# Shared experts' outputs as rounded products, with the rounding on GpSimd, in a gated attention and mixture-of-experts block

**Trace summary.** One profiled execution on the slowest core, in us unless ns is written; L12 is line 12 of the kernel. 1 busy time (PEld: TensorE's weight loads), 2 busy tenths in 40 slices (PEclk: granted clock), 3 DMA queues, 4 the chain that ended last, 5 costly groups with the idle time before them and its releaser, 6 DMA issues.

```text
span 108.7 us, 1888 instructions
## 1 busy us (share of the span) xinstructions
PE 101.1 (93%) x639; PEld 79.5 (73%) x639; DVE 79.7 (73%) x164; ACT 70.6 (65%) x113; POOL 55.9 (51%) x102
## 2 busy tenths in 40 slices
PE   6798999998899999999698999999999999999990
PEld 6676795755488478459468997666699999999870
DVE  0169886758879979979983441865899998888871
ACT  5355574795966957867794239957688667777500
POOL 7813598889888898899999287004000000000000
PEclk9999999999999999999999999999999999999999
DMA  3999999999397029724000000000499100000002
GB/s 49 317 293 246 395 421 417 404 386 334 160 287 281 12 51 387 320 35 164 0 0 6 0 0 0 3 0 9 152 342 384 55 0 0 0 0 6 0 0 84
DMA packets 4701, 16.31 MB, mean 150 GB/s; under 512 B 605, under 2 KB 1643, under 8 KB 4435
## 3 DMA queue, kind: packets, MB, share of 16 engines
q1 hardware_dynamic: 4547, 15.95, 41.6%
q10 hardware_dynamic: 144, 0.23, 1.0%
HBM read 15.93 MB, written 0.25 MB: 149 GB/s over the span
## 4 chain that ended last, share of the span: by engine, by line
PE 57%; DVE 24%; ACT 8%; issue 5%; DMA 4%; SPq 0%; ACTq 0%
PE ring L891 5%; PE ring L760 5%; PE score_ps L711 5%; PE ring L893 5%; PE ring L892 5%; DMA wkq_space<-in_wkq_dram 4%; DVE probs L1266 4%; PE attn_ps L784 4%; DVE row_sum L1259 4%; PE score_ps L922 3%; PE score_ps L925 3%; PE ring L641 3%; PE score_ps L921 3%; PE ring L682 3%; PE ring L684 2%
## 5 line engine op out<-in xcount | busy, mean ns | idle before, releaser
L1139 ACT ACTIVATE keyproj<-ring 128x896 f32<-128x896 f32 x16 | 14.7, 921 | 8.8 <-PE ring L893 8.7
L784 PEld LDWEIGHTS attn_ps<-wkq_space,mixT 128*112 128x112 f32 x128 | 14.2, 177 | 2.9 <-issue 2.2
L784 PE MATMUL attn_ps<-wkq_space,mixT 128*112 128x128 f32 x128 | 15.2, 275 | 0.4 <-issue 0.3
L891 PE MATMUL ring<-hT_hi,w_hi 128*128 128x448 f32 (+2 forms) x36 | 14.1, 393 | 0.2
L892 PE MATMUL ring<-hT_lo,w_hi 128*128 128x448 f32 (+2 forms) x36 | 12.6, 351 | 0.0
L893 PE MATMUL ring<-hT_hi,w_lo 128*128 128x448 f32 (+2 forms) x36 | 12.6, 351 | 0.0
L549 POOL TENSOR_TENSOR w_lo<-w_full,w_hi 128x256 fp32r<-128x256 f32 x16 | 11.7, 732 | 1.3
L1488 DVE TENSOR_TENSOR keyproj<-keyproj,ctx_space 128x896 f32<-128x896 f32 x11 | 12.0, 1087 | 0.0
L1007 ACT ACTIVATE square_junk<-ctx_space 128x1500 bf16<-128x1500 f32 x8 | 11.6, 1444 | 0.0
L891 PEld LDWEIGHTS ring<-hT_hi,w_hi 128*128 128x128 f32 x36 | 6.8, 188 | 1.7 <-issue 0.7
L711 PE MATMUL score_ps<-keyproj,xnT 128*64 128x448 f32 x32 | 7.8, 564 | 0.0
(11 more groups left out here) (187 smaller groups left out, 250.9 us busy)
## 6 DMA issues: line engine op xcount, KB each, us to landing
ctx_space<-in_ctx_dram SPq DMA_DIRECT2D x4, 1500.0 KB, 10.9
ctx_space<-gates_dram SPq DMA_DIRECT2D x1, 1568.0 KB, 9.6
wvo<-in_w_dram SPq DMA_DIRECT2D x3, 512.0 KB, 4.8
wvo<-in_wvo_dram SPq DMA_DIRECT2D x1, 1024.0 KB, 10.3
ctx_head<-in_w_dram SPq DMA_DIRECT2D x2, 512.0 KB, 6.8
wkq_space<-in_wkq_dram SPq DMA_DIRECT2D x1, 512.0 KB, 7.1
mixT<-in_w_dram SPq DMA_DIRECT2D x1, 512.0 KB, 11.1
ctx_head<-in_ctx_head_dram SPq DMA_DIRECT2D x1, 480.0 KB, 8.4
```

Of the source, the lines that this page charges most:

```text
L784: last = nc.tensor.matmul(attn_ps[0:ROWS, 0:D], mixT[:, s, :], M[:, s, :], start=(s == 0), stop=(s == HEADS - 1))
L891: nc.tensor.matmul(sums, hi, hT_hi[:, cols], start=True, stop=False)
L1139: nc.scalar.activation(hidden(e), ring[:, 2 * (e % 2):2 * (e % 2) + 2, 0:TOKENS], ACT.Silu).then_inc(S["hidden_ready"], 1)
```

**Timings so far.**

| what | value |
|---|---|
| time, median of 3 | 111.03 us (110.47 to 111.79) |
| profiled execution | 110.7 us, span 108.7 us |
| TensorE busy | 101.1 us, 93% |
| VectorE busy | 79.7 us, 73% |
| ScalarE busy | 70.6 us, 65% |
| GpSimd busy | 55.9 us, 51%, none after 76 us |
| granted TensorE clock | 9 tenths or more in all 40 slices |
| one fp32 output (L909 x4) in the chain that ended last | 1.50 us |
| one three-product output in it (experts 3 to 14) | 1.2 us |
| GpSimd, remainder of 120x1024 | 2.40 us |

**Reference program.**

```python
x = x + tanh(g_xattn) * cross_attention(layernorm(x), ctx)     # 448 tokens, 128 wide, causal mask
# feed-forward: 2 shared and 14 routed experts, top 2 of the router
h = layernorm(x);  xf = h
gates = softmax(xf @ router_w);  masked = top-2 of gates, divided by their sum
expert(rw, W1, W2) = silu((xf * rsqrt(mean(xf*xf) + eps) * rw) @ W1) @ W2      # 128 -> 256 -> 128
x = x + tanh(g_ffn) * (sum_e masked[:, e] * expert_e + shared_0 + shared_1)
```

**Modification.** The shared experts 0 and 1 leave the list of experts with full fp32 outputs. Their second weights are loaded into a staging tile, scaled there, and split by GpSimd into rounded values and remainders, as the routed ones are. GpSimd also rounds their silu values and forms the remainders, where it split two experts' weights before. TensorE runs the hidden products of experts 2 to 6 ahead of the output of expert 0, and the output of expert 1 behind the spreading of the gates; in the loop the hidden products now come ahead of the output. On ScalarE one more silu stands ahead of the gates' copies, and each silu comes ahead of the rounding that it followed. The squares of the context go back in place.

```diff
-WHOLE = [0, 1, 2, EXPERTS - 1]
+WHOLE = [2, EXPERTS - 1]
 PARTED = [e for e in range(EXPERTS) if e not in WHOLE]
+GATED = PARTED[SHARED:]
+SPLIT_ORDER = GATED[0:5] + PARTED[0:SHARED] + GATED[5:]
...
-AHEAD = 6
+AHEAD = 7
...
@@ SyncE
             sp.wait_ge(S["w1_scaled_ready"], 12)
+            sp.dma_start(stage_pair[:, :], A["w2_shared"].rearrange("p e c d -> p (e c d)"))\
+                .then_inc(S["w2_shared_loaded"], 16)
             second_four(1)
...
@@ GpSimd
-            pool.wait_ge(S["logits_ready"], 1)
-            split_w2(PARTED[9:11])
-            pool.wait_ge(S["gatesT_ready"], 1)
-            split_w2(PARTED[11:])
+            for e in range(SHARED):
+                pool.wait_ge(S["hidden_ready"], e + 1)
+                nc.gpsimd.tensor_copy(hidden_part(hi_slots, e), hidden(e))\
+                    .then_inc(S["shared_hi_ready"], 1)
+                pool.wait_ge(S["shared_hi_ready"], e + 1)
+                nc.gpsimd.tensor_tensor(hidden_part(lo_slots, e), hidden(e),
+                                        hidden_part(hi_slots, e).bitcast(FP32), ALU.subtract)\
+                    .then_inc(S["shared_lo_ready"], 1)
+
+            split_w2(SPLIT_ORDER[10:])
...
@@ TensorE
-            next_hidden(2)
-            output_whole(0, out_sums).then_inc(S["expert_done"], 1)
-            next_hidden(3)
-            output_whole(1, out_sums).then_inc(S["expert_done"], 1)
-            next_hidden(4)
+            for e in range(2, AHEAD):
+                next_hidden(e)
+            output_parted(0, out_sums).then_inc(S["expert_done"], 1)
             pe.wait_ge(S["x1T_ready"], 1)
             pe.wait_ge(S["gates_ready"], 1)
...
-            next_hidden(5)
+            next_hidden(AHEAD)
...
-            next_hidden(6)
+            output_parted(1, out_sums).then_inc(S["expert_done"], 1)
             output_whole(2, out_sums).then_inc(S["expert_done"], 1)
-            next_hidden(7)
             for e in range(3, EXPERTS - 1):
+                if e + AHEAD - 2 < EXPERTS:
+                    next_hidden(e + AHEAD - 2)
                 output_parted(e, out_sums).then_inc(S["expert_done"], 1)
-                if e + AHEAD - 1 < EXPERTS:
-                    next_hidden(e + AHEAD - 1)
...
@@ ScalarE
-            silu(3)
-            silu(4)
+            for e in range(3, 6):
+                silu(e)
...
-            for e in range(5, 7):
+            for e in range(6, 8):
                 silu(e)
             for e in range(3, 5):
                 round_hidden(e)
-            silu(7)
             for e in range(8, EXPERTS):
+                silu(e)
                 round_hidden(e - 3)
-                silu(e)
             for e in range(EXPERTS - 3, EXPERTS - 1):
                 round_hidden(e)
```

More of the change, by code:

```diff
@@ L168, in build @@
         mixT = sb("mixT", [P, HEADS, ROWS])
-        square_junk = sb("square_junk", [P, CTX_COLS], BF16)
+        square_junk = sb("square_junk", [P, 4 * D], BF16)
         ident = sb("ident", [P, P])
@@ L220, in second_weights @@
         def second_weights(e):
-            stage, place = second_stages[PARTED.index(e) // 4], PARTED.index(e) % 4
+            if e < SHARED:
+                stage, place = stage_pair, e
+            else:
+                stage, place = second_stages[GATED.index(e) // 4], GATED.index(e) % 4
             return stage[:, place * HIDDEN:(place + 1) * HIDDEN]
@@ L342, in build @@
             first_filled first_hi_ready first_lo_ready
+            shared_hi_ready shared_lo_ready
             squares_done guard_max_ready guard_rows_ready guard_ready
@@ L451, in second_four @@
             def second_four(n):
-                e = PARTED[4 * n] - SHARED
+                e = GATED[4 * n] - SHARED
                 sp.dma_start(second_stages[n][:, :],
@@ L464, in _ @@
                 .then_inc(S["w1_pair_loaded"], 16)
-            sp.dma_start(w2_whole[:, 0:SHARED, :, :], A["w2_shared"]).then_inc(S["w2_shared_loaded"], 16)
-            for n in (2, 3):
+            for n in range(len(WHOLE)):
                 sp.dma_start(w2_whole[:, n, :, :], A["w2"][:, WHOLE[n] - SHARED, :, :])\
@@ L556, in split_w2 @@
                     weights = second_weights(e).rearrange("p (c d) -> p c d", c=2)
-                    pool.wait_ge(w2_loaded[n // 4], 16)
+                    if e < SHARED:
+                        pool.wait_ge(S["w2_shared_scaled"], 1)
+                    else:
+                        pool.wait_ge(w2_loaded[GATED.index(e) // 4], 16)
                     nc.gpsimd.tensor_copy(w2_hi[:, n, :, :], weights)\
                         .then_inc(S["w2_hi_ready"], 1)
-                    pool.wait_ge(S["w2_hi_ready"], n + 1)
+                    pool.wait_ge(S["w2_hi_ready"], SPLIT_ORDER.index(e) + 1)
                     nc.gpsimd.tensor_tensor(w2_lo[:, n, :, :], weights,
@@ L587, in _ @@
             second_scale(1)
-            split_w2(PARTED[0:5])
+            split_w2(SPLIT_ORDER[0:5])
             second_scale(2)
@@ L591, in _ @@
             pool.wait_ge(S["w2_shared_loaded"], 16)
-            nc.gpsimd.tensor_tensor(w2_whole[:, 0:SHARED, :, :], w2_whole[:, 0:SHARED, :, :],
-                                    tanh_col[:, 1:2].unsqueeze(2).unsqueeze(3)
-                                    .to_broadcast([P, SHARED, 2, D]), ALU.mult)\
+            nc.gpsimd.tensor_tensor(stage_pair[:, :], stage_pair[:, :], tanh_col[:, 1:2]
+                                    .to_broadcast([P, SHARED * HIDDEN]), ALU.mult)\
                 .then_inc(S["w2_shared_scaled"], 1)
-            split_w2(PARTED[5:9])
+            split_w2(SPLIT_ORDER[5:10])
             second_scale(PAIRS - 1)
@@ L900, in output_whole @@
             def output_whole(e, sums, cols=slice(0, TOKENS)):
[L902 to L907, removed]
+                pe.wait_ge(S["w2_whole_loaded"], 16 * len(WHOLE))
+                pe.wait_ge(S["hidden_gated"], e - SHARED + 1)
                 for c in range(2):
                     last = nc.tensor.matmul(sums, w2_whole[:, WHOLE.index(e), c, :],
-                                            hidden(e)[:, c, cols], start=(e in (0, EXPERTS - 1) and c == 0),
+                                            hidden(e)[:, c, cols], start=(e == EXPERTS - 1 and c == 0),
                                             stop=(e == EXPERTS - 1 and c == 1))
@@ L917, in output_parted @@
                 hi, lo = (hidden_part(slots, e) for slots in (hi_slots, lo_slots))
-                pe.wait_ge(S["w2_split_ready"], n + 1)
-                pe.wait_ge(S["hidden_hi_ready"], n + 1)
+                pe.wait_ge(S["w2_split_ready"], SPLIT_ORDER.index(e) + 1)
+                if e < SHARED:
+                    pe.wait_ge(S["shared_hi_ready"], e + 1)
+                else:
+                    pe.wait_ge(S["hidden_hi_ready"], GATED.index(e) + 1)
                 for c in range(2):
-                    nc.tensor.matmul(sums, w2_hi[:, n, c, :], hi[:, c, :], start=False, stop=False)
+                    nc.tensor.matmul(sums, w2_hi[:, n, c, :], hi[:, c, :], start=(e == 0 and c == 0),
+                                     stop=False)
                     nc.tensor.matmul(sums, w2_lo[:, n, c, :], hi[:, c, :], start=False, stop=False)
-                pe.wait_ge(S["hidden_lo_ready"], n + 1)
+                if e < SHARED:
+                    pe.wait_ge(S["shared_lo_ready"], e + 1)
+                else:
+                    pe.wait_ge(S["hidden_lo_ready"], GATED.index(e) + 1)
                 for c in range(2):
@@ L999, in evacuate_own, with square_sum @@
                         nc.scalar.activation(dst[0], src, ACT.Copy).then_inc(S["act_drained"], 1)
-            def square_sum(n, column, src):
+            def square_sum(n, column, dst, src):
                 if n:
                     act.wait_ge(S["squares_done"], n)
-                rows, cols = src.shape[0], src.shape[1]
-                nc.scalar.activation(square_junk[0:rows, 0:cols], src, ACT.Square,
-                                     accum_out=guard_parts[0:rows, column:column + 1])\
+                rows = src.shape[0]
+                nc.scalar.activation(dst, src, ACT.Square, accum_out=guard_parts[0:rows, column:column + 1])\
                     .then_inc(S["squares_done"], 1)
@@ L1013, in context_squares @@
                     act.wait_ge(ctx_loaded[b // 2], 16)
-                    square_sum(GROUPS + b, GROUPS + b, ctx_all[:, b % CTX_SLOTS, :])
+                    place = ctx_all[:, b % CTX_SLOTS, :]
+                    square_sum(GROUPS + b, GROUPS + b, place, place)
             def softmax_exp(t, half):
@@ L1030, in fold_squares @@
                 act.wait_ge(*evacuated(f"A{g}"))
-                square_sum(g, g, A_hi[:, 4 * g:4 * g + 4, :].rearrange("p h d -> p (h d)")
+                square_sum(g, g, square_junk[:, :], A_hi[:, 4 * g:4 * g + 4, :].rearrange("p h d -> p (h d)")
                            .bitcast(FP32))
@@ L1157, in _ @@
             nc.scalar.activation(x1T, x1T_ps, ACT.Copy).then_inc(S["x1T_ready"], 1)
```

(12 more changed lines are left out.)

**Estimate beforehand.** TensorE was taken to bound the kernel from 65.7 us, VectorE finishing last near the end. Up to the steady loop 2.0 - 0.6 - 0.35, about 1.0 us, plus 0.8 us at the end: 1.8 to 1.9 us more, 112.8 us, range 111.6 to 113.8.

**Effect.** New time over old: 1.0313, so slower.

The changed kernel took 114.67 us (median of 10, 114.05 to 115.79) beside 111.35 us for the kernel before (median of 10): 1.0313 of it, 95% interval 1.0255 to 1.0371. It is slower, as forecast, but by 3.3 us and not by the 1.8 us from the prediction's starting median of 111.03 to its 112.8; the range ended at 113.8 us. The profiled execution took 115.25 us with a span of 113.3 us.

What follows compares the result with a forecast made beforehand.

Steps and rivals of the forecast that it cites:

- TensorE saves 0.6 us by the cheaper outputs: Shared experts on TensorE: two full-precision outputs at 1.5 us become three rounded products at 1.2 us, saving 0.6 us.
- GpSimd's work is done before TensorE asks for it, so it costs nothing: Shared experts' values on GpSimd: the new work ends near 72 us, before TensorE asks for it.
- TensorE waits 2.0 us for the third silu, and the transposes start about 2.5 us later: Before the gates: TensorE waits 2.0 us from 68.3 us; transposes start at about 75.4 instead of 72.9 us.
- ScalarE's rounding behind silu at the end costs 0.8 us net: Loop end: rounding 12 behind silu 15 adds 2.0 us, hidden products of expert 15 come 1.2 us sooner; net 0.8 us.
- The way to the other side: Rival: the new wait only replaces waits around the gates, VectorE keeps ahead at the end; only 0.6 us counts, 110.4 us.

**Why the prediction had the direction right and the size wrong.**

The change made the kernel 3.3 us slower. About half of that is a cause that the prediction left out: GpSimd's rounding and subtraction of the shared experts' values, and the four weight splits behind them, run at the same time as VectorE's chain that forms the gates, and stretch it from 4.6 to 8.8 us, so that TensorE waits for the gates. The changed kernel with GpSimd held back until the gates were formed took 113.09 us instead of 114.67, and 1.0165 of the kernel before: 1.8 us, as much as was forecast, with an interval of 1.0032 to 1.0297. The kernel before with only the rounding and subtraction added, and two of its weight splits behind them, had its chain stretched to 7.9 us and took 116.4 us instead of 111.45, 4.4% more by the ratio.

- **TensorE saves 0.6 us by the cheaper outputs.** Nearly right. An fp32 output takes 1.50 us in the changed kernel's chain of waits, and a three-product output 1.24 us from its first product (84.42 us) to the next expert's (85.66 us): 0.5 us for two.
- **GpSimd's work is done before TensorE asks for it, so it costs nothing.** This is the step that failed. Its end was right (72.5 us for the shared experts' values, forecast near 72), and TensorE never waited for its results. But it was weighed only by who reads its output, and what it does to VectorE's chain was put at nothing without a reason. A VectorE operation with two tensors from SBUF was 0.22 us long when GpSimd was idle and as long as 1.91 us beside GpSimd's subtraction, ending 0.08 us after it. Reductions stayed at 0.21 us beside the same work. With GpSimd held, large operations with one tensor in PSUM, the memory that TensorE writes, stayed at 1.09 us beside weight splits. The Trainium skill, "SBUF — State Buffer", section "Who interferes with whom", states it: VectorE with two SBUF inputs and a GpSimd instruction that reads SBUF contend for one shared pair of ports, and the one that comes second "fully blocks". The trace agrees, 1.91 beside 0.22 us. It also states that VectorE with at most one SBUF input, outside some faster modes, does not contend, as the reductions show.
- **TensorE waits 2.0 us for the third silu, and the transposes start about 2.5 us later.** The wait was 1.92 us, and TensorE's queue did reach the transposes at 76.2 us, 75.6 us by the clock of the trace before, since everything ran 0.6 us later; 75.4 was forecast. But a start needs both the queue and the gates, and the gates came at 77.5 us. Hence a further wait of 1.47 us, which the forecast did not have. It is as large as the 1.5 us by which the measured 3.3 exceeds the forecast 1.8, but that close a match is in part luck: by the traces the output of expert 2 begins 4.15 us later, of which 1.24 us are the hidden products of one more expert, done by then. That leaves 2.9 us where 1.0 was forecast, and some 0.4 us of the excess are not the wait for the gates. That the queue was second shows in two runs. With the output of expert 0 put into the wait for the silu the transposes came no sooner while the gates were late (11.36 us behind the first product of expert 2, and 11.35 without the move), and no execution was faster than 114.45 us. Once GpSimd was held, the same move brought 1.2 us (111.89 us after 113.09).
- **ScalarE's rounding behind silu at the end costs 0.8 us net.** The mechanism was right, and the last gate came 7.2 us after the last hidden products, 7.1 forecast. From the output of expert 2 to the end both traces take nearly the same time (31.6 us, and 31.8 before), though 1.24 us of hidden products are already done: 1.1 us are lost there, 0.8 forecast. The order by itself is worth more: with GpSimd held and the wait filled, putting each rounding ahead of the silu again took the ratio to the kernel before from 1.0077 to 0.9893, and 1.4 us in the traces. Part of it is that the subtractions, not only the last gate, came late: TensorE stood 0.48 us before the remainders of expert 13 and another 0.32 us before the last outputs, where in the old order it ran through.
- **The way to the other side, 110.4 us, if only the saved products count.** It needed three things undone. With GpSimd held, the wait filled and the old rounding order, the kernel took 110.13 us, 0.9893 of the kernel before (0.9809 to 0.9978).

What stays open: how the three costs of the change (the stretched chain, the wait for the silu, the late rounding) share the time exactly. Each was measured with the others present or taken away in one order only, and the intervals of the comparisons are up to 2.8% wide. The spans of the two profiled executions differ by 4.6 us and the medians by 3.3.

**What to carry to other kernels.**

Before giving idle GpSimd new work, look at what VectorE does in the same stretch: a chain of many short operations with two SBUF inputs can lose most of a GpSimd instruction's length at one step (here 1.7 us beside one of 2.1 us), even when nobody waits for GpSimd's results. Place such work beside reductions or operations with a PSUM input, which kept their durations here, or hold it by one wait until the chain is through; the kernel before had such a wait for one weight split, and the change dropped it. And where two things must arrive (a queue and its data), a cut in the one that comes first is worth nothing until the other is cut.

**What the runs showed of the hardware that was not expected.**

GpSimd is held up by VectorE too. With GpSimd held until the gates were there and one output moved into TensorE's wait, the last weight split met VectorE's large operations with two SBUF inputs: its subtraction took 1.46 us instead of 0.73, and those took 1.30 and 1.62 us instead of 1.09.

```profile
79.56 1.30 DVE L1517 TENSOR_TENSOR ctx_lo<-keyproj,ctx_hi 128x896 fp32r<-128x896 f32 x1
80.78 1.62 DVE L1508 TENSOR_TENSOR keyproj<-keyproj,ctx_space 128x896 f32<-128x896 f32 x1
```

```profile
79.99 1.46 POOL L573 TENSOR_TENSOR w_lo<-wvo,w_hi 128x256 fp32r<-128x256 f32 x1
```

One operation with a single tensor was stretched as well: `gate_inv`, a 112x4 tensor times a column of scalars, took 0.41 us beside GpSimd's subtraction and 0.23 us without. The runs do not show why.

TensorE's clock fell around long waits. In the kernel before with the added GpSimd work, in a wait of 3.56 us, it fell to half (0.50, 1.2 GHz) before work resumed and stayed there for some 9 us more, in which a 128x448 product took 0.37 us from start to start, where it takes 0.20 us at full clock. In the changed kernel with one output moved into the wait, after a wait of 2.72 us for the gates, it was still full as work resumed, fell to half 1 to 2 us later and came back some 7 us after that. The profiled execution of the changed kernel, with waits of 1.92 and 1.47 us and work between them, kept its full clock; in others of its executions the mean granted clock was 0.985, and they were no slower. So a late chain can cost more than its lateness: in the profiled execution of the kernel before with the added GpSimd work the chain was 3.3 us longer, and the half clock cost another 4.0 us.
